# Cross-attention and mixture-of-experts on eight cores: value products on four column tiles, denominators moved by a swap product

**Profile.** The page is one execution under the profiler, slowest core; times in us unless marked ns, Lnnn a source line. Parts: engine busy times, 40 slices in busy tenths (PEclk is TensorE's granted clock), DMA queues, the critical chain, the costliest instruction groups (busy, mean ns, idle before and its releaser), DMA issues.

```text
span 201.6 us, 3712 instructions; the slowest of 8 cores (195.2 to 201.6 us)
## 1 busy us (share of the span) xinstructions
PE 151.5 (75%) x1380; PEld 113.4 (56%) x1380; DVE 138.5 (69%) x433; ACT 84.3 (42%) x133; POOL 33.3 (17%) x38
## 2 busy tenths in 40 slices
PE   0578959468592979699949999994997525658992
PEld 0477858356382857476639668664855303534661
DVE  2764683349857974989975499995399899884500
ACT  2228733174216257455533745752243672241000
POOL 2524011028004021200420120222000112100000
PEclk9999979969669699999996999999799985585899
DMA  6894858999633204942893195392059996000000
GB/s 115 237 301 131 178 38 240 316 350 327 227 112 118 76 10 121 354 154 100 262 375 123 27 337 239 50 339 84 3 190 299 323 312 284 5 0 0 3 0 23
DMA packets 11015, 34.18 MB, mean 170 GB/s; under 512 B 1978, under 2 KB 5248, under 8 KB 10992
## 3 DMA queue, kind: packets, MB, share of 16 engines
q1 hardware_dynamic: 10150, 33.70, 52.6%
q10 hardware_dynamic: 842, 0.18, 0.6%
HBM read 33.82 MB, written 0.06 MB: 168 GB/s over the span
## 4 chain that ended last, share of the span: by engine, by line
DVE 26%; PE 17%; issue 10%; POOL 4%; ACT 2%; DVEq 0%; POOLq 0%
PE PS L1444 6%; PE PS L1152 3%; PE PS L1170 3%; POOL rstd L420 2%; DVE rden L856 2%; POOL room_r L435 2%; DVE rden L858 2%; DVE top_g L913 2%; DVE score L910 1%; DVE biased L911 1%; DVE v_sb L799 1%; PE PS L1260 1%; DVE room_p L831 1%; ACT room_x L513 1%; ACT room_p L533 1%
## 5 line engine op out<-in xcount | busy, mean ns | idle before, releaser
L533 ACT ACTIVATE room_p<-PS,sc_bias,sc_scale 125x896 f32<-125x896 f32 (+1 forms) x24 | 26.4, 1098 | 31.9 <-PE PS L1161 31.9
L1143 PE MATMUL PS<-room_r,room_w 128*128 128x376 f32 x96 | 24.1, 396 | 8.6 <-POOL room_r L435 5.5
L1170 PE MATMUL PS<-room_p,v_sb 125*64 125x112 f32 (+1 forms) x384 | 25.5, 278 | 2.6 <-DVE room_b L842 1.7
L1170 PEld LDWEIGHTS PS<-room_p,v_sb 125*64 125x64 f32 (+1 forms) x384 | 21.2, 148 | 9.0 <-issue 3.6
L1143 PEld LDWEIGHTS PS<-room_r,room_w 128*128 128x128 f32 x96 | 19.0, 222 | 12.5 <-POOL room_r L435 7.8
L1152 PE MATMUL PS<-room_w,room_r 128*125 128x256 f32 (+1 forms) x144 | 25.4, 331 | 0.0
L420 POOL TENSOR_TENSOR rstd<-var_eps,neg_half 112x1 f32<-112x1 f32 (+2 forms) x13 | 9.0, 689 | 98.4 <-DVE var_eps L746 98.4
L831 DVE TENSOR_SCALAR room_p<-room_p 125x896 f32<-125x896 f32 (+1 forms) x24 | 22.4, 933 | 2.4 <-ACT room_p L533 2.0
L1260 PE MATMUL PS<-w_raw,ownT 128*64 128x384 f32 x128 | 23.0, 494 | 0.0
L1152 PEld LDWEIGHTS PS<-room_w,room_r 128*125 128x125 f32 (+1 forms) x144 | 21.8, 223 | 1.9 <-issue 1.0
L513 ACT ACTIVATE room_x<-room_x 128x1125 f32<-128x1125 f32 x16 | 18.2, 1139 | 9.0 <-DMA room_x<-in_head 9.0
(11 more groups left out here) (145 smaller groups left out, 217.9 us busy)
## 6 DMA issues: line engine op xcount, KB each, us to landing
w_raw<-in_wgu SPq DMA_DIRECT2D x16, 768.0 KB, 7.9
room_x<-in_head SPq DMA_DIRECT2D x16, 562.5 KB, 4.8
w_raw<-in_wd SPq DMA_DIRECT2D x4, 768.0 KB, 7.1
room_x<-in_tail SPq DMA_DIRECT2D x8, 375.0 KB, 8.5
room_x<-in_wd SPq DMA_DIRECT2D x2, 768.0 KB, 9.5
room_p<-in_wd SPq DMA_DIRECT2D x2, 768.0 KB, 11.5
x_sb<-in_x SPq DMA_DIRECT2D x1, 448.0 KB, 9.6
room_a<-in_wq SPq DMA_DIRECT2D x1, 256.0 KB, 3.0
```

What stands on the lines that cost most here:

```text
L533: return nc.scalar.activation(p[0:rows].rearrange("p r j x -> p r (j x)"), score_banks(rows), ACT.Exp, bias=sc_bias[0:rows, b, chunk:chunk ...
L1143: ins = mm(PS[:, j, 0:KP], w, c, start=(i == 0), stop=(i == len(terms) - 1))
L1170: ins = mm(PS[GR * q:GR * (q + 1), O_BANK, (y * KH + j) * PR:(y * KH + j + 1) * PR], v[0:rows, j * 2 + q, y:y + 2].rearrange("p y d -> p ( ...
```

**Old kernel.**

| | before |
|---|---|
| median of 3 runs | 202.56 us (201.88 to 204.68) |
| the profiled execution | 203.75 us |
| its span, slowest core | 201.6 us |
| TensorE products busy | 151.5 us, 75% |
| TensorE weight loads busy | 113.4 us, 56% |
| VectorE busy | 138.5 us, 69% |
| ScalarE busy | 84.3 us, 42% |
| GpSimd busy | 33.3 us, 17% |

**Computes.**

```python
q = _nan_clean(proj(hs, Wq, bq, S))
k = _nan_clean(proj(at, Wk, bk, T))
v = _nan_clean(proj(at, Wv, bv, T))
scores = jnp.einsum('bhsd,bhtd->bhst', q, k) / scale
...
scores = jnp.where(attend, scores, -10000.0)
scores = jnp.clip(scores, -50.0, 50.0)
probs = jax.nn.softmax(scores, axis=-1)
...
probs = probs / (probs.sum(axis=-1, keepdims=True) + 1e-08)
ctx = jnp.einsum('bhst,bhtd->bhsd', probs, v)
ctx = ctx.transpose(0, 2, 1, 3).reshape(B, S, H)
delta = _nan_clean(ctx @ Wo.T + bo)
```

**Modification.**

- A value product has 32 stationary columns (two column slots of 16: values and ones for the even head of a pair, ones and values for the odd one) and 56 moving ones; four of them go to four column tiles of TensorE. There are twice as many products, each with a quarter of the result. The result fits in 224 columns where it had 448.
- ScalarE copies the values and the outputs out of PSUM; VectorE did both. The values are saved without their bias. A product of the bias with the output weights, made once, is added to the output bias.
- Numerators and denominators of a head lie 16 partitions apart. A product with a constant matrix (`swap`) moves the denominators to the rows of the numerators; a third product adds the share of the general path, zero otherwise. VectorE takes the reciprocal straight from PSUM.
- The factor 1 + 1e-8 of the denominators is put into the ones. Queries are cleaned in four groups, where they were cleaned batch by batch.

```diff
-        v_sb = sb("v_sb", [KC + 1, 2, TC, NV, 3, PAIR])
+        v_sb = sb("v_sb", [KC + 1, 2, TC, PAIRS, 4, HD])
...
+            def copy_values(rows, bank, buf, c0, chunks):
+
+                return nc.scalar.copy(v_sb[0:rows, buf, c0:c0 + chunks, :, 0:4:3],
+                                      PS[0:rows, bank, 0:chunks * H].rearrange("p (c g y d) -> p c g y d", c=chunks, g=PAIRS, y=2))
...
+            def save_output(b):
+                act.wait_ge(pv_done, (b + 1) * TC)
+
+                after(act, aoT_ready, b - 1)
+                after(act, den_psum, b - 1)
+                nc.scalar.copy(o_sb[:, b % 2], o_psum).then_inc(o_saved, 1)
...
+            def attention_output(b):
+
                 dve.wait_ge(o_saved, b + 1)
...
+                step(nc.vector.scalar_tensor_tensor(out=own[:], in0=o_sb[:, b % 2, 0], scalar=side_sb[:, 0:1], in1=o_extra[:, b, 0],
+                                                    op0=ALU.mult, op1=ALU.add))
+                step(nc.vector.scalar_tensor_tensor(out=own[:], in0=o_sb[:, b % 2, 1], scalar=side_sb[:, 1:2], in1=own[:],
+                                                    op0=ALU.mult, op1=ALU.add))
+                dve.wait_ge(den_psum, b + 1)
+                nc.vector.reciprocal(rden[:], den_bank).then_inc(den_read, 1)
+                dve.wait_ge(den_read, b + 1)
+                nc.vector.tensor_tensor(aoT[:, :, b * S:(b + 1) * S], own[:].rearrange("p (j s) -> p j s", j=KH),
+                                        rden[:].rearrange("p (j s) -> p j s", j=KH), ALU.mult).then_inc(aoT_ready, 1)
...
-                if hc == 2 and 1 < u < B - 2:
-                    queries_cleaned(u + 2, qT_ready)
-                if u == 1 and hc == 0:
-                    queries_cleaned(3, qT_ready)
...
+                if hc == 1 and u in (1, 2):
+                    queries_cleaned(u + 1, qT_ready)
...
+                    dve.wait_ge(bias_psum, 1)
+                    nc.vector.tensor_tensor(bo_bc[:], od_bank, bo_bc[:], ALU.add).then_inc(bias_saved, 1)
...
-                        for q in range(2):
-                            ins = mm(PS[GR * q:GR * (q + 1), O_BANK, (y * KH + j) * PR:(y * KH + j + 1) * PR],
-                                     v[0:rows, j * 2 + q, y:y + 2].rearrange("p y d -> p (y d)"), p[0:rows, q * 2 + y, j],
+                        for r in range(ROW_TILES):
+                            ins = mm(PS[r * RT:(r + 1) * RT, O_BANK, (y * KH + j) * S:(y * KH + j + 1) * S],
+                                     v[0:rows, j * ROW_TILES + r, 2 * y:2 * y + 2].rearrange("p a d -> p (a d)"),
+                                     p[0:rows, r, j, y * S:(y + 1) * S],
                                      start=(first and y == 0 and j == 0), stop=last, skip_group_check=True)
+                return ins
+
+            def swap_products(out, extra):
+
+                for y in range(2):
+                    ins = mm(den_bank, swap_sb[:, y], out[:, y], start=(y == 0), stop=(y == 1 and extra is None))
+                if extra is not None:
+                    ins = mm(den_bank, ident[:], extra[:, 1], start=False, stop=True)
                 return ins
...
+            def denominators(b):
+                pe.wait_ge(o_saved, b + 1)
+                token_bank_next(den_read, b + 1)
+                swap_products(o_sb[:, b % 2], o_extra[:, b]).then_inc(den_psum, 1)
...
+                if hc == 0:
+                    if u == 1:
+                        project_bias()
+                    denominators(u - 1)
```

More of the change, by code:

```diff
@@ L74 @@
 LIMIT = 10000.0
+ONES = 1.0 + 1e-8
 EXP_MIN, EXP_MAX = 1.9287498479639178e-22, 5.184705528587072e21
@@ L99, in build @@
         side_sb = sb("side_sb", [128, 2])
-        bv_bc = sb("bv_bc", [KC + 1, H])
-        bv_cnt = sb("bv_cnt", [KC + 1, H])
+        bv_sb = sb("bv_sb", [128, KH])
+        bv_cols = sb("bv_cols", [128, KH, TT])
+        swap_sb = sb("swap_sb", [128, 2, 128])
         bo_bc = sb("bo_bc", [TT, H])
@@ L244, in build @@
         V_BANK, S_BANK, O_BANK, T_BANK = (0, 1), 2, 6, 7
-        o_psum = PS[:, O_BANK, 0:4 * PR].rearrange("p (y j h s) -> p y j h s", y=2, j=KH, h=2)
+        o_psum = PS[:, O_BANK, 0:4 * S].rearrange("p (y x) -> p y x", y=2)
+        den_bank = PS[:, T_BANK, 0:PR]
         od_bank = PS[0:TT, T_BANK, 128:128 + H]
@@ L389, in _ @@
             for dst, src in ((woT, wo_in), (gate_sb, gate_w), (sg_sb, sg_in), (su_sb, su_in), (sd_sb, sd_in),
-                             (before, before_in)):
+                             (before, before_in), (swap_sb, swap_in)):
                 sp.dma_start(dst[:], src).then_inc(small_in, 16)
@@ L458, in general @@
                 pool.wait_ge(pv_done, TC)
-                pool.wait_ge(g_qT, B - 2)
+                pool.wait_ge(g_qT, 2)
                 for b in range(B):
@@ L466, in _ @@
             branch_to_general(pool, "pool")
+            pool.wait_ge(bias_loaded, 80)
+            nc.gpsimd.tensor_copy(bv_cols[:], bv_sb[:].unsqueeze(2).to_broadcast([128, KH, TT])).then_inc(bv_ready, 1)
             def shift_tokens():
-                pool.wait_ge(small_in, 16 * 11)
+                pool.wait_ge(small_in, 16 * 12)
                 nc.gpsimd.tensor_tensor(x_sb[:], x_sb[:], beta_bc[:].unsqueeze(1).to_broadcast([TT, NT, H]), ALU.add
@@ L542, in exps, with values @@
                 exponentials(chunk_rows(c), p_sb[:, n % 3], u, HT * TC + c).then_inc(exp_done, 1)
+            def copy_values(rows, bank, buf, c0, chunks):
+                return nc.scalar.copy(v_sb[0:rows, buf, c0:c0 + chunks, :, 0:4:3],
+                                      PS[0:rows, bank, 0:chunks * H].rearrange("p (c g y d) -> p c g y d", c=chunks, g=PAIRS, y=2))
+            def values(v, part):
+                act.wait_ge(v_psum, v * 2 + part + 1)
+                after(act, pv_done, (v - 1) * TC)
+                if part == 0:
+                    copy_values(KC, V_BANK[0], v % 2, 0, 2).then_inc(v_ready, 1)
+                else:
+                    copy_values(KC + 1, V_BANK[1], v % 2, 2, 1).then_inc(v_ready, 1)
+            def save_output(b):
[3 more added lines that the diff above has]
+                nc.scalar.copy(o_sb[:, b % 2], o_psum).then_inc(o_saved, 1)
             def tokens_turned(t):
@@ L596, in first_side @@
                     turned_saved(2, QUERIES[1], token_columns(TT))
+                    values(0, 1)
                     sum_head(1, 0)
@@ L605, in first_side @@
                 if hc == 4:
+                    values(1, 0)
                     sum_head(2, 0)
@@ L608, in first_side @@
                     turned_saved(4, QUERIES[3], token_columns(TT + S))
+                    values(1, 1)
                     sum_head(2, 1)
@@ L619, in side @@
                     tokens_turned(t)
+                if hc in (3, 4) and v < B:
+                    values(v, hc - 3)
                 if hc in (3, 4) and u + 2 < B:
@@ L651, in _ @@
             exps(0)
+            values(0, 0)
             sum_head(0, 1)
@@ L656, in _ @@
                 first_side(2 * c + 1)
+            save_output(0)
             act.wait_ge(flag_ready, 1)
@@ L661, in _ @@
                 for c in range(TC):
+                    if u > 1 and c == 0:
+                        save_output(u - 1)
                     if u * TC + c + 1 < B * TC:
@@ L683, in hidden_turned @@
                 nc.scalar.copy(hT[:, part], PS[:, i]).then_inc(hT_saved, 1)
+            save_output(B - 1)
             silu_shared()
@@ L783, in count_keys @@
                                                     in1=count_in_sb[:, 0:1], op0=ALU.mult, op1=ALU.add))
-                nc.vector.tensor_scalar(bv_cnt[:], bv_bc[:], count[:, 0:1], None, ALU.mult)
                 for buf in range(2):
-                    ins = nc.vector.tensor_copy(v_sb[:, buf, TC - 1, :, 1], count[:, 0:1].unsqueeze(2).to_broadcast([KC + 1, NV, PAIR]))
+                    ins = nc.vector.tensor_scalar(v_sb[:, buf, TC - 1, :, 1:3],
+                                                  count[:].unsqueeze(2).unsqueeze(3).to_broadcast([KC + 1, PAIRS, 2, HD]), ONES, None, ALU.mult)
                 step(ins)
@@ L795, in virtual_key @@
                                         ).then_inc(sum_ready, 1)
[L797 to L813, removed]
             def queries_saved(cols, src, number):
@@ L820, in queries_saved, with queries_cleaned @@
                                         ALU.add).then_inc(q_saved, 1)
[L822 to L826, removed]
+            def queries_cleaned(i, ready, step=step):
+                cols = QUERIES[i]
+                n = cols.stop - cols.start
+                dve.wait_ge(q_saved, i + 1)
+                if ready is qT_ready:
+                    after(dve, qT_ready, i)
+                clean(qT[:, :, cols], q_raw[:, :, cols], clean_a[:, :, 0:n], clean_m[:, :, 0:n], ready, step)
             def clip(n):
@@ L832, in clip @@
                 ins.then_inc(p_ready, 1)
[L834 to L843, removed]
@@ L959, in _ @@
             clip(0)
```

(61 more changed lines are left out.)

54 lines of the change are left out of this document (17 added, 37 removed).

**Outcome.** Faster: a run takes 6.9% less time than it did.

| | before | after |
|---|---|---|
| median | 202.22 us (200.06 to 204.68, 4 runs) | 186.97 us (186.8 to 189.31, 4 runs) |
| span of the profiled execution | 201.6 us | 184.9 us |
| TensorE products busy | 151.5 us | 146.8 us |
| VectorE busy | 138.5 us | 113.5 us |
| ScalarE busy | 84.3 us | 91.4 us |

The kernel is faster: the ratio is 0.9306, with a 95% interval of 0.9189 to 0.9423.

What follows compares the result with a forecast made beforehand. The prediction took TensorE to bound the batch loop, with VectorE costing only through TensorE's idle time. Its terms, -8 -2 +2.4 +5.5 -1 = -3.1 us, gave 199.4 us, range 192.5 to 206.

Steps and rivals of the forecast that it cites:

- TensorE comes first, and VectorE costs only through its idle time: Loop over the batches, 66 to 163 us: TensorE busy 82.54 of 97.00 us; VectorE costs only through TensorE's 14.5 idle us.
- the 8 us that were expected of it: Batch loop, 66 to 163 us: 8 of TensorE's 14.5 idle us were to go, and 2 more before 66 us.
- VectorE's relief of some 3 us a batch: Batch loop: VectorE loses value saves, output saves and four denominators, gains two short products: some 3 us less a batch.
- The value products would take 0.1 us more a chunk, 2.4 us in all: 24 value-product chunks: 32 narrow records replace 16 wide ones; weight loads at 33 ns each add 0.1 us a chunk.
- The swap product would cost 5.5 us in the loop: Three float32 products, six records, about 0.8 us each time, seven times in the batch loop: 5.5 us more for TensorE.
- ScalarE has room, so moving the evacuations relieves VectorE: Batch loop: ScalarE, busy 48.61 of 97.00 us, takes about 1.3 us a batch of saves from VectorE.
- About 1 us at the end of attention: Last value product to the projection: 4.06 us become about 3 us, a gain of 1.
- The way to slower: Value-product chunks: narrow records still cost 48 ns, 1.54 us a chunk, some 11 us more, about 210 us; slower by over 2%: 0.16.

**Why the forecast had the direction right and the size wrong.**

The forecast was 199.4 us with a range of 192.5 to 206; the change took the kernel from 202.22 to 186.97 us. The direction was a weak call: the forecast is 1.6% below the kernel before, and within 2% had the larger chance (0.44, against 0.40 for faster).

The main cause is the shorter division on VectorE. At the head of each batch VectorE had to move the denominators to the rows of the numerators (four operations, 1.11 us), take the reciprocal (0.85 us) and multiply in three parts (0.85 us), all ahead of the token rows that TensorE waits for in the next steps. The change leaves one reciprocal and one product. With nothing changed but this (the light division), on the kernel before, the time was 190.1 us beside 204.15 for the kernel before, a ratio of 0.9442 or some 11 us; the value products, the evacuations and the rest stayed as they were. That run left out the crossing of the denominators, which the change does with the swap product, and half of the heads. From the ninth chunk of value products to the end of the last it took 9.6 us less, of the 12.2 that the change saves there. The reverse, the changed kernel with the long division, was not run.

**TensorE comes first, and VectorE costs only through its idle time.** This step was incomplete. From the ninth chunk on TensorE's idle time fell from 9.2 to 1.7 us, so the 8 us that were expected of it for a somewhat longer stretch were well judged, as was VectorE's relief of some 3 us a batch (138.5 to 113.5 us busy). But the waits cost more than their length. With the light division alone TensorE did the same 746 records of that stretch in 66.98 us, not 70.87, and its granted clock was 1.00 and not 0.96 of full speed. In the kernel before the clock of this stretch fell only around and behind the two waits for token rows (2.8 and 2.7 us), to 0.81 over 9 us and 0.79 over 8 us, and stood at 1.00 in the 22 us between. That is some 6.8 us at the lower level, which can cost 3.4 us at most. So of the 9.6 us by which the stretch got shorter 3.9 are the same products done faster, and most of the 3.9 came from the clock, for which the forecast had no term. The Trainium skill, on the page "TensorE: Matmul & The Clock Gate", says in its Part 1 that the throttled state is the default and that activity releases it; the traces here agree, 1.00 with 3.5 us of idle time in the stretch, 0.93 with 11.5. The sum of idle time alone does not set the clock: with 11.4 us spent waiting for the output copy, in the changed kernel with both copies on VectorE, it was 0.86.

**The value products would take 0.1 us more a chunk, 2.4 us in all.** Wrong in sign, and the largest error of the sum, 5.9 us. It took the pace of the score products, 33 ns a weight load, for a floor (32 at that pace are 1.06 us, so even then the term was 0.07 us a chunk, 1.7 in all). The 32 weight loads of a narrow chunk take 0.45 us, 14 ns each, and the chunk takes 0.53 us to the start of the next group and 0.60 to its end, where sixteen wide products took 0.92 and 0.99. In time this was worth 3.5 us: the changed kernel with wide products again took 190.49 us. It was worth little while VectorE held TensorE up: the kernel before with narrow products alone, half of their results left out, took 202.36 us beside 203.21, TensorE's idle time rose by 2.3 us in the stretch and its clock fell from 0.96 to 0.93.

**The swap product would cost 5.5 us in the loop.** Each takes 0.85 us, as expected, but not all of it shows: issuing every swap product twice added some 5.4 us of work and made the changed kernel 3.4 us slower (190.32 us). If the first of each pair costs as much, the term was 2.1 us too large.

**ScalarE has room, so moving the evacuations relieves VectorE.** Room was not the point; the order was. With the value copies back on VectorE the changed kernel was faster still, 184.61 us, although VectorE then had 9.0 us more to do. A likely reason, seen at one place and not shown to make the gain: ScalarE waits in its own order for the projection of values, with a context sum behind it that VectorE needs. The Trainium skill advises in "TensorEngine Tiling (Array Packing)", section "PSUM Bottleneck", to use both ScalarE and VectorE for evacuation; this case agrees with it, as the fastest kernel here has the outputs on one and the values on the other. The output copy does belong on ScalarE, once a swap product waits for it: with both copies on VectorE TensorE stood for 16.6 us ahead of the swap products and the kernel took 207.42 us. But on the kernel before, moving both copies to ScalarE and nothing else gave 206.01 us, a ratio of 1.0166. The evacuations alone are no source of the gain; the output copy on ScalarE is a condition of the swap product.

**About 1 us at the end of attention.** Held in size: from the last value product to the output projection it took 4.06 us and takes 2.7 (143.18 to 145.89 us in the trace after).

**The way to slower**, narrow records at the 48 ns of today's weight loads, did not come about: the loads took 14 ns.

The separate effects, from different runs and not additive, are about -11 us for the division (-14 by the medians of its set), -3.5 for the narrow products, +3.4 for the swap products, +2.4 for the value copies on ScalarE, and none to be seen for the grouping of the queries. They sum to some -9 to -12 us against -15.3 measured. Taken together on the kernel before, the light division and the narrow products alone took 186.26 us, a ratio of 0.9235 or some 15 us: as much as the whole change. So what the swap products and the value copies cost comes back somewhere. Where it does was not tried by itself; the output copy on ScalarE in the presence of the short division is one candidate, argued only, and the intervals of the ratios are wide enough to hold part of it.

**What to carry to other kernels.**

An engine that is busy for 88% of a loop can still be held by a short chain on another one: look for the operations that stand ahead of what it waits for, and shorten those before its own work. Work taken off an engine that waits turns into waiting, and for TensorE into a lower clock as well, so test a faster part with the wait in place and with it gone. When a product is put at the head of an in-order queue, the copy that feeds it must be on an engine that gets to it at once.

**What the runs showed of the hardware that I had not expected.**

- Value products on four column tiles, 125 rows by 32 stationary columns with 56 moving ones, go at 16.6 ns a record from the start of the group to the start of the next (32 in 0.53 us), and their weight loads at 14 ns (32 in 0.45 us). Score products on four row tiles, 32 rows by 125 columns with 112 moving ones, go at 40 ns (16 in 0.64 us), and their weight loads at 33 ns (16 in 0.53 us). The pace of one shape of tile is not that of the other.
- Less work for TensorE came with a lower clock: narrow products alone took the granted clock of the stretch from 0.96 to 0.93, with 2.3 us more idle time. In the kernel before the clock of that stretch fell at the two longest waits (2.8 and 2.7 us), to 0.81 over 9 us and 0.79 over 8 us, and nowhere else.
- A VectorE operation on 32 partitions by 112 elements takes 0.27 us, as one on 128 partitions by 112 does (0.28 us): four partial moves cost four full ones.

```profile
L863 DVE TENSOR_TENSOR aoT<-room_b,rden 32x112 f32<-32x112 f32 x16 | 4.3, 269 | 0.5
L860 DVE TENSOR_TENSOR aoT<-room_b,rden 128x112 f32<-128x112 f32 x8 | 2.2, 276 | 0.3
```

These two rows are groups of VectorE in the kernel before.
